# Two attentions with sixteen-wide heads: values computed once and spread by transfers, exponentials weighed before they are normalised, score halves interleaved

### What does this kernel compute?

```python
# layer 0, cross attention: q from x, keys and values from ctx (64 wide)
qp = q @ Wq.T
k, v = jnp.split(latent_kv @ Wkv_expand.T, 2, axis=-1)      # 16 heads of 16 each
scores = jnp.einsum('bhqd,bhkd->bhqk', qh, kh) / sqrt(HD)
scores = jnp.where(tril, scores, finfo.min)
out = jnp.einsum('bhqk,bhkd->bhqd', softmax(scores), vh)
x = x + out.reshape(b, sq, H) @ Wout.T
# layer 1, self attention: 16 query heads, 4 key and value groups, biases, no output product
q  = jnp.einsum('bse,hed->bhsd', x, Wq) + bq
kg = jnp.einsum('bse,ged->bgsd', x, Wk) + bk
vg = jnp.einsum('bse,ged->bgsd', x, Wv) + bv
x = x + einsum(softmax(causal(q k / sqrt(d))), v)
```

### What was edited?

Both attentions are rewritten inside `small_attention`. Values are made once for each token (`v_rows`, with a column of ones beside each head's sixteen), stored to DRAM by one transfer and read back by four into block-diagonal `v_blocks`, whose zeros are written once. The unnormalised exponentials are turned and weighed with tokens as the output's rows, the ones give the sums, and VectorE divides the 256 outputs instead of the 512 probabilities. The products of the two score halves alternate, and the queries' blocks are made by one or two instructions in place of two or eight. The pipeline is one step longer. In the self attention the final turning goes, and GpSimd normalises the input. Loads of other stages go from SyncE's queue to GpSimd's, since SyncE now moves the values.

```diff
+    v_rows = [sb(f"v_rows{u}", [P, own, GROUPS, vd]) for u in range(2)]          # vd = HD + 1, own = PER if cross else 1
+    v_blocks = [sb(f"v_blocks{u}", [P, TB, PER, GROUPS, vd]) for u in range(2)]
+        def _(sp):
+            sp.wait_ge(blank, 4)
+            for t in range(TILES):
+                u = t % 2
+                sp.wait_ge(v_ready, t + 1)
+                wait_count(sp, v_in[u], 64 * (t // 2))
+                sp.dma_start(v_stage[u], v_rows[u][:, :, :, :].rearrange("p r g d -> p r (g d)")).then_inc(v_staged, 16)
+                sp.wait_ge(v_staged, 16 * t + 16)
+                wait_count(sp, o_made, t - 1)
+                for r in range(PER):
+                    sp.dma_start(v_blocks[u][SEQ * r:SEQ * r + SEQ, :, r, :, :].rearrange("k b g d -> k b (g d)"),
+                                 v_stage[u][:, r % own, :].rearrange("(b k) n -> k b n", b=TB)).then_inc(v_in[u], 16)
+        def _(pool):
+            for u in range(2):
+                nc.gpsimd.memset(v_blocks[u][:, :, :, :, :], 0.0).then_inc(blank, 1)
+                nc.gpsimd.memset(v_rows[u][:, :, :, HD], 1.0).then_inc(blank, 1)
+            if beside:
+                beside(pool)
+            if not cross:
+                for t in range(TILES):
...
+                    wait_count(pool, turned, t)
+                    nc.gpsimd.tensor_scalar(xn[:, :], x_sb[:, t, :], moments.moments[:, t, 0:1], moments.factors[:, t:t + 1],
+                                            ALU.subtract, ALU.mult).then_inc(xn_ready, 1)
...
-            def values(t, u):
-                for n in range(TB // parts):
-                    for half in range(parts):
-                        b = parts * n + half
-                        rows = slice(kin * half, kin * half + kin) if cross else slice(0, P)
-                        for c in range(kchunks):
-                            last = nc.tensor.matmul(ps_values[half][:, n * vw:(n + 1) * vw], srcT[u][rows, c, b, :, :]..., w["v"][rows, c, :], ...)
+            def keys_values(t, u):
+                if cross:
+                    halves = (slice(0, CTX), slice(CTX, 2 * CTX))
+                    for m, rows in enumerate(halves):
+                        nc.tensor.matmul(ps_k[m], w["k"][rows, 0, m * P:(m + 1) * P], ctxT[u][rows, :], start=True, stop=True)
+                    for m, rows in enumerate(halves):
+                        last = nc.tensor.matmul(ps_v[m], ctxT[u][rows, :], w["v"][rows, 0, m * P:(m + 1) * P], start=True, stop=True)
+                else:
...
+                    for c in range(KC):
+                        last = nc.tensor.matmul(ps_v[0], xnT[u][:, c, :], w["v"][:, c, :], start=(c == 0), stop=(c == KC - 1))
...
             def scores(t):
                 for p in range(2):
-                    nc.tensor.matmul(ps_scores[p][:, 0:256], ident16, causal16, ...)
-                    for m in range(KC):
-                        for b in range(TB):
-                            last = nc.tensor.matmul(ps_scores[p][rows, m * P:(m + 1) * P], kT[half, m, rows], q_blocks[half, m, b, :, :]...)
+                    nc.tensor.matmul(ps_scores[:, 512 * p:512 * p + 256], ident16, causal16, ...)
+                for m in range(KC):
+                    for b in range(TB):
+                        for p in range(2):
+                            last = nc.tensor.matmul(ps_scores[rows, 512 * p + m * P:512 * p + (m + 1) * P], kT[half, m, rows], q_blocks[half, m, :, rows], ...)
...
             def weigh(t, u):
-                        last = nc.tensor.matmul(ps_o[half, m * P + b * SEQ:m * P + (b + 1) * SEQ], v_blocks[u][:, b * GROUPS + g, :, :]..., probsT[:, at:at + SEQ], ...)
+                        last = nc.tensor.matmul(ps_o[b * SEQ:(b + 1) * SEQ, g * PER * vd:(g + 1) * PER * vd], expsT[:, at:at + SEQ], v_blocks[u][:, b, :, g, :], ...)
...
-            def softmax_tail(t):
-                s2(nc.vector.reduce_sum(total[:, :], exps[:, :, :], axis=X_AXIS))
-                s2(nc.vector.reciprocal(inverse[:, :], total[:, :]))
-                nc.vector.tensor_tensor(probs..., exps[:, :, :], inverse..., ALU.mult).then_inc(probs_ready, 1)
+            def outs_ready(t):
+                s2(nc.vector.reciprocal(inverse[:, :], o_view[:, :, HD]))
+                nc.vector.tensor_tensor(outs[:, :, :], o_view[:, :, 0:HD], inverse..., ALU.mult).then_inc(o_ready, 1)
...
-            run_steps(dve, step, -2, TILES, 2, TILES - 3)
+            run_steps(dve, step, -2, TILES + 1, 2, TILES - 3)
...
-        def load_ups_and_downs(sp):
-            load_experts(sp, f_up, d["f_up"])
-            load_experts(sp, f_down, d["f_down"])
+        def load_ups_and_downs(pool):
+            load_experts(pool, f_up, d["f_up"], got_f)
+            load_experts(pool, f_down, d["f_down"], got_f)
...
-                            [], [(got_e, 7 * 16)], False, {...}, background=load_ups_and_downs)
+                            [], [(got_e, 7 * 16)], False, {...}, beside=load_ups_and_downs)
```

More of the change, by code:

```diff
@@ L91 @@
 class Moments:
+    LAST_LINKS = 12
     def __init__(self, nc, sb, consts):
@@ L197, in small_attention @@
 def small_attention(nc, name, scope, moments, x_sb, consts, ident, ident16, causal16, made, loaded, cross, w,
-                    ctx32=None, beside=None, background=None):
+                    ctx32=None, beside=None):
     sb, pb, sem = scope(name)
     kin = CTX if cross else P
-    kchunks = 1 if cross else KC
+    vd = HD + 1
+    block_w = GROUPS * vd
+    own = PER if cross else 1
     xn = sb("xn", [P, DIM])
     xnT = [sb(f"xnT{u}", [P, KC, P]) for u in range(2)]
-    srcT = [sb(f"srcT{u}", [P, kchunks, TB, 4, SEQ]) for u in range(2)]
+    ctxT = [sb(f"ctxT{u}", [P, P]) for u in range(2)] if cross else None
@@ L213, in small_attention @@
     tried = sb("tried", [P, 1])
-    q_blocks = sb("q_blocks", [P, KC, TB, PER, SEQ])
+    q_blocks = sb("q_blocks", [P, KC, PER, P])
     kT = sb("kT", [P, KC, P])
-    v_blocks = [sb(f"v_blocks{u}", [P, TB * GROUPS, PER, HD]) for u in range(2)]
+    v_rows = [sb(f"v_rows{u}", [P, own, GROUPS, vd]) for u in range(2)]
+    v_blocks = [sb(f"v_blocks{u}", [P, TB, PER, GROUPS, vd]) for u in range(2)]
+    v_stage = [nc.dram_tensor(f"{name}_v_stage{u}", (P, own, block_w), F32, kind="Internal").ap() for u in range(2)]
@@ L230, in small_attention @@
[L230 to L238, removed]
+    outs = sb("outs", [P, HEADS, HD])
+    oT = sb("oT", [P, KC, P]) if cross else None
@@ new lines, in small_attention @@
+    ps_T, ps_q, ps_pT, ps_o = pb("ps_T"), pb("ps_q"), pb("ps_pT"), pb("ps_o")
+    ps_kv, ps_scores = pb("ps_kv", 1024), pb("ps_scores", 1024)
+    ps_k = [ps_kv[:, 0:P], ps_kv[:, 512:512 + P]] if cross else [ps_kv[:, 0:P], ps_kv[:, P:2 * P]]
+    ps_v = [ps_kv[:, P:2 * P], ps_kv[:, 512 + P:512 + 2 * P]] if cross else [ps_kv[:, 512:512 + GROUPS * HD]]
+    ps_oT, ps_out = ps_T[:, 0:DIM], ps_pT[:, 0:DIM]
+    o_view = ps_o[:, 0:GROUPS * PER * vd].rearrange("p (h d) -> p h d", d=vd)
+    blank, xn_ready, turned, xnT_ready = sem("blank"), sem("xn_ready"), sem("turned"), sem("xnT_ready")
@@ L239, in small_attention @@
+    kv_made, q_made, q_ready, k_ready, v_ready = (sem(n) for n in ("kv_made", "q_made", "q_ready", "k_ready", "v_ready"))
+    v_staged, v_in = sem("v_staged"), [sem(f"v_in{u}") for u in range(2)]
     scores_made, scores_out, shifted_ready, exps_ready = (sem(n) for n in ("scores_made", "scores_out", "shifted_ready", "exps_ready"))
-    probs_turned, probsT_ready = sem("probs_turned"), sem("probsT_ready")
-    probs_ready, o_made, oT_ready, out_made, x_ready = (sem(n) for n in ("probs_ready", "o_made", "oT_ready", "out_made", "x_ready"))
+    exps_turned, expsT_ready, o_made, o_ready = (sem(n) for n in ("exps_turned", "expsT_ready", "o_made", "o_ready"))
@@ L253, in keep_busy @@
                     nc.tensor.matmul(ps_o[:, :], ident, consts[:, 0:512], start=True, stop=True)
-            if cross:
-                keep_busy(6)
+            keep_busy(6 if cross else 1)
             for s, n in loaded:
@@ L264, in turn, with queries @@
                 last.then_inc(turned, 1)
-            def keys_queries(t, u):
+            def keys_values(t, u):
                 pe.wait_ge(xnT_ready, t + 1)
-                for m in range(KC):
-                    for c in range(kchunks):
-                        nc.tensor.matmul(ps_k[:, m * P:(m + 1) * P], w["k"][0:kin, c, m * P:(m + 1) * P],
-                                         srcT[u][0:kin, c, :, 0, :], start=(c == 0), stop=(c == kchunks - 1))
+                wait_count(pe, v_ready, t)
+                if cross:
[7 more added lines that the diff above has]
+                        for c in range(KC):
+                            nc.tensor.matmul(ps_k[m], w["k"][:, c, m * P:(m + 1) * P], xnT[u][:, c, :],
+                                             start=(c == 0), stop=(c == KC - 1))
+                    for c in range(KC):
```

(156 more changed lines are left out.)

107 lines of the change are left out of this document (57 added, 50 removed).

### What does the profiler show before the change?

The page is one execution under the profiler, slowest core; times in us unless marked ns, Lnnn a source line. Parts: engine busy times, 40 slices in busy tenths (PEclk is TensorE's granted clock), DMA queues, the critical chain, the costliest instruction groups (busy, mean ns, idle before and its releaser), DMA issues. The chain is left out here.

```text
span 1311.3 us, 33068 instructions
## 1 busy us (share of the span) xinstructions
PE 1228.9 (94%) x12845; PEld 948.2 (72%) x12846; DVE 772.9 (59%) x1978; ACT 525.3 (40%) x1507; POOL 224.2 (17%) x293
## 2 busy tenths in 40 slices
PE   3999899999999889999979999999989998899997
PEld 1777688788888668987957777777658886646664
DVE  3788755444554565553257888888858998302221
ACT  0666454334433312221045555565526664112221
POOL 0500000000000000000145455554300000132222
PEclk9999999999999989999589999999998998799999
DMA  8200000000000066000002111112164000122221
GB/s 260 98 0 0 1 1 1 0 0 0 0 0 0 1 178 159 0 0 14 20 11 51 51 40 34 48 49 50 38 226 158 0 0 32 44 76 39 39 45 14
DMA packets 53673, 58.27 MB, mean 44 GB/s; under 512 B 12140, under 2 KB 45548, under 8 KB 52968
## 3 DMA queue, kind: packets, MB, share of 16 engines
q1 hardware_dynamic: 49528, 53.14, 14.3%
q0 software_dynamic: 4080, 4.22, 1.6%
HBM read 47.85 MB, written 10.40 MB: 44 GB/s over the span
## 5 line engine op out<-in xcount | busy, mean ns | idle before, releaser
L1520 ACT ACTIVATE xattn_exps<-xattn_ps_s,xattn_top 128x256 f32<-128x256 f32 x256 | 118.0, 475 | 77.6 <-DVE xattn_top L1588 77.6
L601 PEld LDWEIGHTS attn_ps_q<-attn_xnT,w_b_q 128*128 128x128 f32 x1024 | 118.8, 193 | 12.6 <-issue 12.6
L601 PE MATMUL attn_ps_q<-attn_xnT,w_b_q 128*128 128x128 f32 x1024 | 123.4, 276 | 0.0
L655 PE MATMUL attn_ps_out<-w_b_o,attn_oT 128*128 128x256 f32 x480 | 106.5, 380 | 1.8 <-DVE all_x L836 1.5
L655 PEld LDWEIGHTS attn_ps_out<-w_b_o,attn_oT 128*128 128x128 f32 x480 | 90.0, 190 | 15.1 <-DVE all_x L836 2.4
L709 ACT COPY attn_qT<-attn_ps_q 128x512 f32<-128x512 f32 x64 | 38.0, 594 | 148.2 <-PE attn_ps_q L601 148.2
L1087 POOL TENSOR_TENSOR fold_last_cos<-raw_last,all_consts 64x64 f32<-64x64 f32 x1 | 0.3, 312 | 563.2 <-POOLq L899 563.2
L1595 DVE STREAM_TRANSPOSE xattn_expsT<-xattn_exps 128x1024 f32<-128x1024 f32 x64 | 79.4, 1241 | 20.4 <-ACT xattn_exps L1520 20.4
L1585 DVE TENSOR_REDUCE xattn_raw_top<-xattn_ps_s 128x4 f32<-128x1024 f32 x64 | 77.8, 1216 | 15.8 <-PE xattn_ps_s L1412 15.7
L1412 PE MATMUL xattn_ps_s<-xattn_kT,xattn_qT 64*32 64x256 f32 x2048 | 70.0, 383 | 3.2 <-ACT xattn_exps L1520 3.2
L1422 PE MATMUL xattn_ps_o<-xattn_expsT,xattn_kv 32*64 32x256 f32 x2048 | 63.5, 380 | 4.6 <-DVE xattn_last_scores L1631 3.9
(11 more groups left out here) (318 smaller groups left out, 2611.2 us busy)
## 6 DMA issues: line engine op xcount, KB each, us to landing
xattn_inverse<-xattn_inverse_rows SPq DMA_DIRECT2D x30, 256.0 KB, 4.1
all_c<-in_ctx SPq DMA_DIRECT2D x64, 64.0 KB, 1.8
moe_gate<-in_f_gate SPq DMA_DIRECT2D x8, 512.0 KB, 7.8
moe_up<-in_f_up SPq DMA_DIRECT2D x8, 512.0 KB, 7.6
moe_down<-in_f_down SPq DMA_DIRECT2D x8, 512.0 KB, 9.5
sorted_x<-all_zeros SPq DMA_DIRECT2D x1, 2944.0 KB, 14.2
experts_x_in<-sorted_x SPq DMA_DIRECT2D x23, 128.0 KB, 2.3
all_x<-in_x SPq DMA_DIRECT2D x4, 512.0 KB, 9.3
```

Of the source, the lines that this page charges most:

```text
L601: last = nc.tensor.matmul(ps_q[g % 2][:, h * P:(h + 1) * P], wq[:, c, head * DH:(head + 1) * DH], xnT[u][:, c, :], start=(c == 0), stop=(c ...
L655: last = nc.tensor.matmul(bank[:, 0:DIM], of_heads[:, h, :, :].rearrange("p b q -> p (b q)"), wo[:, h, :], start=(h == 0), stop=(h == HEAD ...
L1520: nc.scalar.activation(exps[g % 2][:, nkeys * k:nkeys * (k + 1)], ps_s[g % 2][:, nkeys * k:nkeys * (k + 1)], ACT.Exp, bias=top[u][:, n:n + ...
```

### What were the times without the change?

| what | before |
|---|---|
| median of the timed executions | 1305.05 us |
| the profiled execution, its span | 1311.3 us |
| TensorE (PE) busy over the span | 1228.9 us, 94% |
| VectorE (DVE) busy over the span | 772.9 us, 59% |
| GpSimd (POOL) busy over the span | 224.2 us, 17% |
| layer 0 cross attention: one step, from one weighing to the next | 90.10 to 97.59 us |
| the same, 90 to 100 us: PE, DVE, ACT busy | 10.00, 8.58, 6.10 us, granted clock 1.00 |
| layer 1 self attention, first normalised tile to last residual | 973.2 to 1108.5 us |
| one step of it, from one weighing to the next | 1040.17 to 1047.75 us |
| the same, 1009 to 1021 us: PE, DVE, ACT busy | 12.00, 11.28, 8.33 us, granted clock 1.00 |
| the same, 985 to 997 us: PE, DVE, ACT busy | 10.21, 9.02, 5.88 us, granted clock 0.72, 353 GB/s of transfers |

### Did it help?

Run time went down by 3.4%.

| what | before | after |
|---|---|---|
| median of the timed executions | 1305.65 us (6) | 1261.62 us (6) |
| ratio, 95% interval | | 0.9662 [0.9625, 0.9698] |
| the profiled execution, its span | 1311.3 us | 1254.2 us |
| cross attention: end (VectorE's first work for the next stage) | 157.81 us | 134.95 us |
| cross attention: step, scores to scores | 7.49 us | 5.21 us |

The kernel is 44 us faster. The cross attention ends 22.9 us sooner and the self attention is 21.9 us shorter: 44.8 us together. The span fell by 57 us because the untouched stages between them took 815.3 us in the profiled execution before and 804.2 in the one after.

What follows compares the result with a forecast made beforehand. TensorE was taken to bound both stages before the change, VectorE the self attention after it. Cross attention's 18 us and self attention's net 6 us made 24 us, giving 1281 us, range 1256 to 1304.

Steps and rivals of the forecast that it cites:

- Cross attention: Cross attention stage: 1.3 us saved a step over sixteen steps, less 3 us for the added step, 18 us.
- Values and keys: Cross attention, TensorE: values from 1.06 us a step to an estimated 0.3; keys, made as a pair, save 0.3.
- The scores: Cross attention, TensorE: alternating the score halves saves about 0.4 us a step.
- the weighing: Cross attention, TensorE: weighing, 1.36 us a step before, saves about 0.3 on four column groups.
- Self attention: Self attention stage: 1.5 us a step over sixteen steps, 24 us, less 16 late start and 2 zeros; net 6 us.
- the prediction's own terms: Self attention, VectorE: query blocks 2.1 to 1.3 us, sum and division (0.68 + 0.69) and normalising (0.41) go, 0.7 added.
- "near 6" for VectorE: Cross attention, VectorE: loses sum and division (0.68 + 0.69), gains about 0.4 of output division, leaving near 6 us.
- The late start: Start of self attention: sixteen GpSimd load issues before the first tile delay it some 16 us, zeros 2 more.
- The bound after the change: Self attention: VectorE becomes the bound at near 6.0 us a step, with TensorE at about 5.3.
- The delay by GpSimd's issues: Self attention: GpSimd issues sixteen loads before normalising the first tile, priced from sixteen earlier issues that took 15.6 us.
- The slow side that the prediction named: Self attention: loads stall GpSimd (24 us), late start lowers TensorE's clock (0.72), spread waits behind them: 1325 us; slower 0.12.
- The spread of the values: Values' transfers in the attention: should hide, since two steps lie between making and weighing.

### Why the prediction came out on the right side with the gain too small

The forecast was 1281 us, 24 us of gain, with the range 1256 to 1304; measured were 1261.62 us and 44 us. The main cause of the 44 us is the shorter step in both attentions, 7.49 to 5.21 us and 7.58 to 5.36 us, and it takes the cuts on TensorE and on VectorE together: with only the values' products put back to four times the kernel lost 24.6 of the 44 us, with only VectorE's sum and 512-wide product put back it lost 37.1, and with both it lost 49.0 and took 1314.37 us, as slow as before or slightly slower. The alternation of the score halves is worth 15.5 us by itself. These shares overlap and do not add to 44. Each of the two cuts is thus needed for the gain; no run makes them without the rest of the change.

Point by point:

- *Cross attention: forecast were 1.3 us a step over sixteen steps, less 3 us for the added step, 18 us.* The stage ended 22.9 us sooner. Values and keys came as forecast (1.06 us less). The scores fell by 0.65 us where 0.4 was put down, the weighing by about 0.7 where 0.3 was, and turning the outputs cost 0.4 where 0.3 was. These come to 2.0 us; turning the exponentials and the output product, each 0.1 to 0.2 us shorter, make it 2.3, the fall of the step. Sixteen steps of that are 36 us; the stage kept only 23 of them. From the first scores to the last it took 82.1 us in place of 110.9, two waits of TensorE for the spread values among them (4.2 us, while the bulk loads run). From the start of the last scores to the next stage it took 18.3 us in place of 12.1. There TensorE waits 5.1 us for the last outputs, which VectorE divides only after the chain of small instructions that prepares the next stage's normalisation, and what follows runs at a granted clock of 0.50: the four output products of the last tile take 2.07 us, those of the tile before 1.13. So the step's gain and the stage's losses were both put too low, and that 18 came near 22.9 is in part luck.
- *Self attention: forecast were 1.5 us a step over sixteen steps, less 18 us of late start, 6 us. This is where the prediction failed.* The stage became 21.9 us shorter. The step was taken to end near 6.0 us with VectorE as the bound; it ended at 5.36, a saving of 2.2, which over sixteen steps is 11 us more. The failed step is an addition: VectorE was busy for 7.1 us of a step (11.28 of 12 us), and the prediction's own terms take off 0.8, 1.37 and 0.41 and add 0.7, which leaves 5.2 and not 6.0. Measured were 5.0. With TensorE's forecast 5.3 as the step the same sum would have given some 36 us in all in place of 24. (In the cross attention "near 6" for VectorE was too high as well, with 5.0 measured, but the forecast there went by TensorE.) The late start was put at 16 us of issues and 2 of zeros; the issues took 11.8 us, so 13.8 in all, 4 us less. With these two the sum gives 2.2 x 16 - 13.8 = 21.7 us. The trace divides it otherwise: the first scores came 15.3 us later after the stage began, from the first to the last it took 34.6 us less, and the end was 2.6 us shorter.
- *The bound after the change.* The prediction let VectorE alone bound the self attention, and that was half of it. VectorE is busy for 50.42 of 54 us, but added TensorE work lengthens the step at once: 1.29 us with the values' products made four times over, 0.6 with the score halves one after the other, where TensorE was busy for 10.65 of 12 us and VectorE for 10.46. TensorE's 0.7 us of waiting a step looked like slack and is none, because it is the wait for query blocks that depend on the queries that TensorE makes last.
- *The delay by GpSimd's issues.* Sixteen loads that GpSimd issues ahead of its first tile were forecast as a cost, and they are one. With each load issued after a tile's normalisation the stage became 12.0 us shorter again and the kernel took 1246.11 us. The price came from the nearest row, 0.975 us for an indirect transfer; a plain one took 0.74. In the Trainium skill, the page "DMA: Bandwidth & Descriptors" says under "Issuing engines are not separate DMA queues" that issuing from several engines saves only the time to start a transfer, usually small beside the transfer itself. The trace agrees for one load (0.74 us against medians of 7.2 and 12.9 until it landed) and shows the other side: sixteen in a row ahead of the first tile, on the engine that normalises it, hold the stage up by 11.8 us.
- *The slow side that the prediction named, 1325 us.* Loads that stall GpSimd until most of their 8 MB have moved did not come: it was done issuing at 952.9 us, while the transfer engines went on at 363 GB/s. The lower clock after the late start did: 0.50 from 951 to 963 us. But with each load issued after a tile, so without the late start, the clock was at 0.50 from 945 to 949 us as well, so the late start is not shown to be its cause.
- *The spread of the values*, one transfer to DRAM and four back for each tile, was forecast to hide. It hides in the self attention (no wait of TensorE is put down to it) and nearly so in the cross attention (4.2 us in all).

Why the halves gain: each product uses 64 rows and 32 columns of the array. With the halves one after the other the second half starts 0.79 us after the first; alternating, all thirty-two take 0.67 us from 91.34 us on. The page "TensorEngine Tiling (Array Packing)" of the Trainium skill says under "Key Properties" that different tiles load weights and multiply in parallel. The trace agrees: sixteen products of one half took 0.64 us before the change, and all thirty-two take 0.67.

What stays open: what the cross attention would gain without its waits for the spread values and for the last outputs, and why its two costs add when both are put back, for which the shared bank is only argued. Neither was tried.

### What carries over to other kernels?

Where two engines are both nearly full, follow one step's dependencies across both before putting a price on a cut: in the self attention each engine's old work, put back alone, cost 1.3 and 1.45 us a step, and both together cost the steady step no more than one. An idle stretch that ends with the arrival of something that the idle engine itself fed is not slack. Transfers moved to an engine that also has work in the chain are priced by their issue time at the place in its order where they stand: here 12 us of a stage were saved by placing sixteen issues between tiles instead of ahead of them.

### What did the runs show of the hardware that was not expected?

- Weighing with weights 32 columns wide, 32 products over 128 rows with 68 columns streamed, takes 0.7 us of a step; with weights 64 columns wide and 32 streamed the same count took 1.36. The mean weight load is 108 ns against 137.
- After some 14 us of near idleness TensorE ran at a granted clock of 0.50 for the next 12 us (7.10 us busy of 12) and was mostly back in the 12 after that (0.90). With the loads issued between the tiles, after a wait of only 2.25 us, it was at 1.00, 0.68 and 0.50 in three stretches of 4 us (937 to 949 us), busy for 1.48, 3.75 and 2.92 us of them. With both costs put back, the values four times over and VectorE's sum and product, it came back later than in the changed kernel: the windows 980 to 1004 us showed 0.50 and the next 0.79, with TensorE busy for 7.59, 9.89 and 11.28 of 12 us.
- More work on TensorE made a step shorter in one place: with VectorE's sum and product back, the self attention's step was 6.81 us at a clock of 0.86 to 0.93; with the values four times over on top it was 6.66 us at 1.00.
- GpSimd's normalisation of a 128 x 256 tile took 1.22 us where VectorE's took 0.41.
